# Summing expert rows in DRAM with scattered additions instead of gathering two rows per token

### What does this kernel compute?

```python
topk_vals, topk_idx = jax.lax.top_k(gate_logits, K)        # K = 2
topk_w = jax.nn.softmax(topk_vals, axis=-1)
h = jax.nn.relu(jnp.einsum('bsh,ehf->bsef', x, w1) + b1)
expert_out = jnp.einsum('bsef,efh->bseh', h, w2) + b2
sel = jnp.take_along_axis(expert_out, topk_idx[:, :, :, None], axis=2)
moe = jnp.sum(topk_w[..., None] * sel, axis=2)
y = x + moe                                                 # then a layer norm over y
```

### What was edited?

`y_tab` gives way to `sum_tab`, one row per token and 128 rows for empty slots. ScalarE's queue fills it with the residual at the start of the block loop. The two softmax weights of a token are computed earlier, written behind the 256 features of its row in `xn_tab`, and come with the gather. VectorE forms a gain per slot from them and multiplies each result row by it; the scatter adds to the table. Each scatter waits until the one before it has landed. Behind the first stage only the sums are loaded and no weighted additions are left; at the end the table is copied to the output from DRAM to DRAM.

```diff
-        xn_tab = [nc.dram_tensor(f"xn_tab{f}", (N, D), F32).ap() for f in range(2)]
-        y_tab = [nc.dram_tensor(f"y_tab{f}", (2 * N + 128 * FFN[f]["NBLK"], D), F32).ap() for f in range(2)]
+        xn_tab = [nc.dram_tensor(f"xn_tab{f}", (N, D + 2), F32).ap() for f in range(2)]
+        sum_tab = [nc.dram_tensor(f"sum_tab{f}", (N + 128, D), F32).ap() for f in range(2)]
...
                     def _(sp):
                         fetch(sp)
-                        sp.wait_ge(s_xn[f], 32 * len(GROUPS))
+                        sp.wait_ge(s_pair, 1)
+                        sp.dma_start(xn_tab[f].rearrange("(w p) d -> p w d", p=W)[:, :, D:D + 2], pair[:],
+                                     allow_slow_non_contiguous=True).then_inc(s_xn[f], 16)
+                        sp.wait_ge(s_xn[f], 32 * len(GROUPS) + 16)
...
+                        dve.wait_ge(s_ee, 1)
+                        vd(v.tensor_scalar(dd[:], ee[:], 1.0, None, ALU.add))
+                        vd(v.reciprocal(kmax[:], dd[:]))
+                        vd(v.tensor_tensor(top1[:], ee[:], kmax[:], ALU.mult))
+                        v.tensor_copy(pair[:, :, 0], kmax[:])
+                        v.tensor_tensor(pair[:, :, 1], top1[:], kmax[:], ALU.subtract)
+                        v.drain().then_inc(s_pair, 1)
...
                         def give(b, k):
 
+                            if b == 0:
+                                pool.wait_ge(s_init, 64)
+                            else:
+                                pool.wait_ge(s_st[(b - 1) % KS], 16 * ((b - 1) // KS + 1))
                             pool.wait_ge(s_ys, b + 3)
-                            g.indirect_dma_start(out=y_tab[f], in_=yb[k][:], in_offset=None,
-                                                 out_offset=bass.IndirectOffsetOnAxis(ap=home[:, b:b + 1], axis=0)
-                                                 ).then_inc(s_st[k], 16)
+                            g.indirect_dma_start(out=sum_tab[f], in_=yb[k][:], in_offset=None,
+                                                 out_offset=bass.IndirectOffsetOnAxis(ap=row[:, b:b + 1], axis=0),
+                                                 compute_op=ALU.add).then_inc(s_st[k], 16)
...
                         for b in range(KS, NBLK):
                             pool.wait_ge(s_xt, b - KS + 3)
+                            pool.wait_ge(s_gain, b - KS + 1)
                             take(b, b % KS)
                             give(b - KS, b % KS)
...
+                        base = (z if f == 0 else xcur)[:, 0:NW, :]
+                        split_rows(act, lambda lo, hi: sum_tab[f][0:N, :].rearrange("(w p) d -> p w d", p=W)[lo:hi],
+                                   lambda lo, hi: base[lo:hi], s_init)
+                        for c in range(KC):
+                            act.dma_start(sum_tab[f][N:N + 128, c * 128:(c + 1) * 128], ones[:]).then_inc(s_init, 16)
...
+                            v.scalar_tensor_tensor(out=gain[:, k:k + 1], in0=xb[k][:, D + 1:D + 2],
+                                                   scalar=second[:, bass.ds(b, 1)], in1=xb[k][:, D:D + 1],
+                                                   op0=ALU.mult, op1=ALU.add).then_inc(s_gain, 1)
...
-                            v.tensor_tensor(yb[k][:], p_y[k % 2][:, 0:D],
+                            v.tensor_tensor(yt[k % 2][:], p_y[k % 2][:, 0:D],
                                             b2[:, bass.ds(ex, 1), :].rearrange("p a m -> p (a m)"), ALU.add
-                                            ).then_inc(s_ys, 1)
+                                            ).then_inc(s_yt, 1)
+                            dve.wait_ge(s_yt, b + 1)
+                            v.tensor_scalar(yb[k][:], yt[k % 2][:], gain[:, k:k + 1], None, ALU.mult).then_inc(s_ys, 1)
...
                         @block.sync
                         def _(sp):
-                            fetch_results(sp, got, s_got)
-                            outs = t["out"].rearrange("(w p) d -> p w d", p=W)
-                            for w in range(0, NW, 5):
-                                sp.wait_ge(s_used, w + 5)
-                                split_rows(sp, lambda lo, hi: outs[lo:hi, w:w + 5, :],
-                                           lambda lo, hi: xcur[lo:hi, w:w + 5, :], s_out)
...
+                            split_rows(sp, lambda lo, hi: t["out"].rearrange("(p w) d -> p (w d)", p=W)[lo:hi],
+                                       lambda lo, hi: sums.rearrange("(p w) d -> p (w d)", p=W)[lo:hi], s_out)
+                            sp.wait_ge(s_out, 32)
...
-                fetch_results(sp, got, s_got)
+                for c in range(0, NW, 5):
+                    split_rows(sp, lambda lo, hi: z[lo:hi, c:c + 5, :], lambda lo, hi: sums[lo:hi, c:c + 5, :], s_got[c // 5])
...
-                def combine(lo, hi):
+                def arrived(lo, hi):
 
                     for w in range(lo, hi):
-                        dve.wait_ge(s_got[w // 5], 64)
-                        weighted(dve, 0, z, got, w, s_c)
...
+                        if w % 5 == 0:
+                            dve.wait_ge(s_got[w // 5], 32)
                         v.bn_stats(st1[:, w, :], z[:, w, :])
```

More of the change, by code:

```diff
@@ L1116, in _ @@
                             sp.wait_ge(s_norm if l == 1 else s_st, w1)
-                            split_rows(sp, lambda lo, hi: xn_rows[lo:hi, w0:w1, :],
+                            split_rows(sp, lambda lo, hi: xn_rows[lo:hi, w0:w1, 0:D],
                                        lambda lo, hi: z[lo:hi, w0:w1, :], s_xn[f])
@@ L1433, in experts @@
             with ExitStack() as keep:
-                wt2 = [sb(f"{name}wt{k}", [W, NW], F32, keep) for k in range(2)]
+                pair = sb(name + "pair", [W, NW, 2], F32, keep)
+                second = sb(name + "second", [128, NBLK], F32, keep)
                 bexp = sb(name + "bexp", [1, NBLK], I32, keep)
                 tok = sb(name + "tok", [128, NBLK], I32, keep)
-                home = sb(name + "home", [128, NBLK], I32, keep)
+                row = sb(name + "row", [128, NBLK], I32, keep)
                 resident = keep.enter_context(ExitStack())
@@ L1466, in experts @@
                     blks = arr("blks", (W, 2 * NW, NBLK))
-                    spare, filled, first_tok, second = [
-                        arr(n, (128, NBLK)) for n in ("spare", "filled", "first_tok", "second")]
+                    filled, first_tok, past = [arr(n, (128, NBLK)) for n in ("filled", "first_tok", "past")]
+                    nowhere = arr("nowhere", (128, 1))
+                    s_pair = sem(name + "pair")
                     p_rank = ph.enter_context(nc.psum_tensor(name + "p_rank", [W, 512], F32))
@@ L1489, in _ @@
                                allow_small_or_imprecise_dtypes=True).then_inc(s_const, 1)
-                        g.iota(spare[:], pattern=[[128, NBLK]], base=2 * N + 1, channel_multiplier=1,
+                        g.iota(nowhere[:], pattern=[[1, 1]], base=N, channel_multiplier=1,
                                allow_small_or_imprecise_dtypes=True).then_inc(s_const, 1)
@@ L1591, in _ @@
                         vd(v.tensor_scalar(bexp[:], bsum[:], NE - 1.0, None, ALU.min))
[L1592 to L1595, removed]
                         dve.wait_ge(s_slot, 1)
                         filled_by = p_slot[:, 0:NBLK]
-                        v.scalar_tensor_tensor(out=filled[:], in0=filled_by, scalar=0.0, in1=spare[:],
-                                               op0=ALU.is_equal, op1=ALU.mult)
                         v.tensor_scalar(first_tok[:], filled_by, -1.0, 0.0, ALU.add, ALU.max)
[L1602 to L1605, removed]
+                        v.tensor_scalar(second[:], filled_by, float(N), None, ALU.is_gt)
+                        v.tensor_scalar(filled[:], filled_by, 0.0, None, ALU.is_equal)
+                        vd(v.tensor_scalar(past[:], filled_by, float(N), -float(N), ALU.is_gt, ALU.mult))
+                        vd(v.tensor_tensor(past[:], past[:], first_tok[:], ALU.add))
+                        v.tensor_copy(tok[:], past[:])
+                        vd(v.scalar_tensor_tensor(out=row[:], in0=filled[:], scalar=nowhere[:, 0:1], in1=past[:],
+                                                  op0=ALU.mult, op1=ALU.add))
                 with phase() as ph:
@@ L1609, in experts @@
                     pack = [sb(f"{name}pack{k}", [128, cf["PK"]], F32, ph) for k in range(KS)]
-                    xb = [sb(f"{name}xb{k}", [128, D], F32, ph) for k in range(KS)]
+                    xb = [sb(f"{name}xb{k}", [128, D + 2], F32, ph) for k in range(KS)]
+                    yt = [sb(f"{name}yt{k}", [128, D], F32, ph) for k in range(2)]
+                    gain = sb(name + "gain", [128, KS], F32, ph)
                     xt = [sb(f"{name}xt{k}", [128, KC, 128], F32, ph) for k in range(2)]
@@ L1620, in experts @@
                     s_xt = sem(name + "xtp")
```

(33 more changed lines are left out.)

### Where does the old version spend its time?

How to read it: one execution, slowest core, us unless ns; L and a number is a source line. 1 busy time by engine, 2 the same in 40 slices (tenths; PEclk the granted TensorE clock), 3 DMA queues, 4 the chain that set the end, 5 groups by cost and what they waited for, 6 DMA issues and landing times. The chain is left out here.

```text
span 3406.5 us, 55058 instructions
## 1 busy us (share of the span) xinstructions
PE 2623.3 (77%) x12376; PEld 2114.4 (62%) x12377; DVE 2016.8 (59%) x4614; ACT 1291.2 (38%) x2957; POOL 1687.9 (50%) x1714
## 2 busy tenths in 40 slices
PE   4688887865888878766995748888887656699993
PEld 3466665654666666555995436666666545699993
DVE  4577676755677767565224748888888773411112
ACT  3233343323333333231331245566556424133331
POOL 0677777713777777401552047777777410122220
PEclk9677777787667777766997878888888776699997
DMA  5566666614665666315777267777877301555555
GB/s 97 151 155 157 158 160 159 152 38 121 154 161 152 156 157 158 87 33 198 214 212 178 67 192 227 225 231 224 235 217 230 108 0 39 214 183 177 182 186 149
DMA packets 211590, 535.97 MB, mean 157 GB/s; under 512 B 61860, under 2 KB 102159, under 8 KB 203337
## 3 DMA queue, kind: packets, MB, share of 16 engines
q0 software_dynamic: 96192, 284.94, 32.3%
q1 hardware_dynamic: 112649, 248.51, 23.7%
q10 hardware_dynamic: 2688, 1.82, 0.2%
HBM read 495.45 MB, written 39.68 MB: 157 GB/s over the span
## 5 line engine op out<-in xcount | busy, mean ns | idle before, releaser
L660 POOL DMA_INDIRECT e_rowbuf<-row_tab,e_idx x1440 | 1430.6, 993 | 787.9 <-DMA e_gates<-gate_tab 333.0
L130 PE MATMUL e_p_z<-e_rowbuf,e_hot 125*126 125x264 f32 (+2 forms) x2880 | 923.2, 477 | 21.4 <-DVE e_rowbuf L926 16.1
L130 PEld LDWEIGHTS e_p_z<-e_rowbuf,e_hot 125*126 125x126 f32 x2880 | 643.6, 234 | 173.8 <-issue 38.5
L130 PE MATMUL e_p_q<-z,e_codet 125*125 x960 | 319.2, 496 | 78.1 <-issue 58.5
L732 ACT ACTIVATE e_zb<-e_p_z 30x264 f32<-30x264 f32 (+1 forms) x480 | 174.8, 378 | 521.8 <-PE e_p_z L130 518.9
L1743 ACT ACTIVATE x_ht<-x_p_h,x_pack 128x128 f32<-128x128 f32 x704 | 200.7, 368 | 437.5 <-PE x_p_h L130 437.5
L130 PEld LDWEIGHTS x_p_h<-x_xt,x_pack 128*128 128x128 f32 x2816 | 337.0, 194 | 6.0
L130 PE MATMUL x_p_h<-x_xt,x_pack 128*128 128x128 f32 x2816 | 337.4, 277 | 0.0
L130 PE MATMUL x_p_y<-x_w,x_ht 128*128 x1408 | 323.4, 379 | 0.0
L130 PEld LDWEIGHTS e_p_q<-z,e_codet 125*125 125x125 f32 x960 | 229.4, 249 | 139.4 <-issue 91.4
L1664 POOL DMA_INDIRECT y_tab<-x_yb,x_home x120 | 119.2, 993 | 394.4 <-DVE x_yb L1771 391.1
(11 more groups left out here) (328 smaller groups left out, 3045.4 us busy)
## 6 DMA issues: line engine op xcount, KB each, us to landing
e_codet<-code_tab SPq DMA_DIRECT2D x144, 610.4 KB
x_pack<-in_pack SPq DMA_DIRECT2D x56, 1030.0 KB, 5.1
x_pack<-in_pack SPq DMA_DIRECT2D x64, 516.0 KB, 3.7
e_rowbuf<-row_tab,e_idx POOLq DMA_INDIRECT x1440, 5.5
x_got<-y_tab SPq DMA_DIRECT2D x20, 560.0 KB
x_w<-in_w SPq DMA_DIRECT2D x16, 512.0 KB, 9.3
x_w<-in_w SPq DMA_DIRECT2D x8, 1024.0 KB, 12.7
row_tab<-kv SPq DMA_DIRECT2D x5, 1120.0 KB
```

Source lines behind the costliest of these rows:

```text
L130: return nc.tensor.matmul(*args, **kw)
L660: g.indirect_dma_start(out=rowbuf[k][:, q, 0:ATT[l]["ROW"]], out_offset=None, in_=row_tab[l], in_offset=bass.IndirectOffsetOnAxis(ap=idx[k ...
```

### How fast was the old version?

| | before |
|---|---|
| median of 3 runs | 3404.3 us |
| profiled execution, its own time | 3408.47 us |
| its span in the profile | 3406.5 us |
| PE busy | 2623.3 us (77%) |
| DVE busy | 2016.8 us (59%) |
| POOL busy | 1687.9 us (50%) |
| HBM read, written | 495.45 MB, 39.68 MB |

### Did it help?

Slower: a run takes 1.1% more time than it did.

The changed kernel takes 3442.97 us (median of 4 runs, 3436.53 to 3445.58 us) against 3405.62 us: a ratio of 1.0109 with a 95% interval of 1.0087 to 1.0132. It is slower by about 37 us, the way that was forecast, but by less than a third of the 121 us. Each stretch runs from the start of one operation to the start of another.

What follows compares the result with a forecast made beforehand. TensorE was taken to set the pace in both expert stages, with the scatter chain exceeding the block in the first. Sum: 3404 + 120 + 10 + 15 + 20 - 22 - 20 = 3527 us; predicted 3525 us, range 3410 to 3630 us.

Steps and rivals of the forecast that it cites:

- the 121 us: Whole launch: the forecast loss, a sum of 3527 us against 3405.62 us before; slower was given 0.82.
- the size of the chain in the first stage: First expert stage: 5.5 us per link against a block of about 3.6 us; 64 links add about 120 us.
- Second stage: Second expert stage's scatter chain: a link of about 7.5 us stands close to the block, about 15 us over 56 blocks.
- the allowance for reading and waking up: Scatter links: a wake-up after each landing and the destination read too, inside the second stage's 7.5 us; no separate size.
- The fill of the table: Start of the scatter chain: filling the table first (3.2 MB) may hold the first link back by 10 us.
- The weights written in 3,125 pieces of 8 bytes: Weight pairs written to the token table behind the weight loads: 20 us allowed for the two stages.
- The gains: Weighted additions removed: about 22 us behind the first stage; about 20 us at the end, with half the loads gone.

### Why the direction was right and the size wrong

**The main cause of the measured loss** is the wait of each adding scatter for the landing of the one before it (the arrival of its rows in the table), in the first expert stage. A link of this chain, from the start of one scatter to the start of the next, takes 4.45 us; TensorE's work on one block of 128 slots takes 3.70 us; so 64 scatters take 280.6 instead of 233.0 us, 47.6 us more. With the wait removed and the adding kept (the blocks added into four tables in turn) they took 232.8 us and the launch 3391.2 us, 52 us under the changed kernel; with the wait kept and plain stores they took 237.0 us and the launch 3396.0 us; with the wait alone put into the kernel before, 237.4 us and 3406.9 us. Neither half alone costs the stage more than 4.4 us. Together they cost 47.6 us, because a plain link of 3.77 us is about as long as a block and an adding link is 0.75 us longer. The Trainium skill, "DMA: Bandwidth & Descriptors", section "Rules for kernel authors", says that an accumulating DMA reads its destination first and writes it later, that another write landing in between is lost, and that one has to wait for the earlier DMA's semaphore: that is why the wait is there. No run here shows such a loss.

**The step that failed: the size of the chain in the first stage, 120 us forecast, 47.6 us measured.** This makes 72 us of the miss. The forecast named the chain as the cost, which was right, and put a link at 5.5 us beside a block of 3.6 us; the traces show 4.45 and 3.70 us. Its figures read as an issue of 0.99 us and a landing of 3.9 us one behind the other, and about 0.6 us for reading the destination and waking up. Three of these parts were off. First, the landing is counted from the start of the issue: with adding, an issue of 1.59 us and a landing of 4.1 us fit into 4.45 us, so the issue was counted twice, 1.0 us a link. Second, the 3.9 us came from a stage in which scatters were issued without waiting; a plain scatter landed in 3.1 to 3.2 us once it was chained. Against these two, adding costs more than was put down: the landing grows by 1.0 us (4.1 against 3.1 us), and the longer issue (1.59 against 0.99 us), which it contains, wasn't priced. The Trainium skill, same page, section "Anatomy of one DMA — SWDGE (gpsimd) path", calls the part of generating descriptors small and variable. If POOL's issue time is that part, this case shows how it varies: the same 128 rows hold POOL for 1.59 instead of 0.99 us when they are added.

**Second stage, 15 us forecast, 0.6 us measured.** The link is an estimated 5.2 us, from the median landing of 4.8 us and the 0.35 us that pass until the next start in the first stage (4.45 less 4.1 us). That is well under the block of 7.2 us, and TensorE stays busy for 100 of 100 us. The forecast had the link at 7.5 us, beside a block of 7.4 us; of the difference the issue counted twice is 1.0 us, the landing, put at the 5.4 us of scatters that nobody waited for, 0.6 us, and the rest the allowance for reading and waking up.

**The fill of the table, 10 us forecast, 20.8 us measured.** From the first gather to the first scatter the first stage takes 8.6 us longer, near the 10 us that were put down, but by luck: the forecast had the first scatter wait for the table. The second stage, for which nothing was put down, takes 12.2 us longer. The first scatter did not wait for the table; it left 0.8 us after its result in both stages, as late scatters do (0.7 us). TensorE's first products waited, for two things. One is a count that ScalarE gives behind the four DMA issues of the fill, which kept its queue busy for 15 us in the first stage and 20 us in the second: with that one line moved ahead of the issues, the first scatters came 3.6 and 6.8 us earlier and the launch took 3432.45 us. The other is the first gathered rows, about 9 us later over both stages together; that the fill's traffic holds them up was not tested.

**The weights written in 3,125 pieces of 8 bytes, 20 us forecast, about 3 us measured.** From the first weight load to the first gather the stages take 1.8 and 1.4 us longer, and VectorE's earlier operations on the weights lie in that stretch too. From the table of token numbers, the gather's indices, to the first gather it is 2.0 us before and 2.1 us after in both stages, so the pieces had landed by then.

**The gains, 42 us forecast, 43 us measured.** The sum was right, by two misses that cancel. Behind the first stage 15.9 us came where 22 were put down: 14.8 us ahead of TensorE's first product for the next attention layer (51.7 us behind the first load of results before, 36.9 us after), and 1.1 us in the 75 us behind it. At the end 27.1 us came where 20 were put down: one copy in DRAM, whose two transfers landed 11.0 and 11.4 us after their issue, instead of loads, additions and stores in a row.

Put together with measured sizes: 47.6 us for the chain, 20.8 us for the starts, 3 us for the pieces, about 3 us more from the last scatter of the first stage to the first load of the sums, less 43 us, is a loss of 31 us; the profiled executions differ by 28.3 us.

### What carries over to other kernels?

Hold a chain of transfers against the work beside it, link by link. Here a link of 3.77 us beside 3.70 us of work cost 4.4 us over 64 scatters, one of 4.45 us cost 47.6 us, about 63 times the difference, and the same chain cost 0.6 us in a stage with blocks of 7.2 us. Before a link is added up, see from where the profile counts a landing: an issue that is contained in it must not be counted again. And take the landing from scatters that wait for each other, if the new ones will. Set starting counts ahead of DMA issues in an engine's program: moving one such line gave 10.4 us here.

### What was not expected of the hardware?

Adding to 128 rows of 1 KB holds POOL for 1.59 us, storing them for 0.99 us. Four DMA issues on ScalarE's queue kept it busy for 20 us (16.27 and 3.57 us) in the second stage while other transfers were under way. A plain scatter landed in 3.2 us when each waited for the last, in 3.9 us when they didn't. A copy of 3.2 MB within DRAM, in two transfers, landed 11.0 and 11.4 us after their issue.
